# Attention, projection and ternary FFN with two layer norms: the five engines' orders written out piece by piece

### What is the reference?

```python
# x: 4 x 2048 x 256 float32, 16 heads of 16 columns
qkv = x @ W_attn + b_attn
q, k, v = jnp.split(qkv, 3, axis=-1)
att = jnp.einsum('bqhd,bkhd->bhqk', q, k) * scale / temperature
bias = slopes[:, None, None] * rel[None, :, :]
bias = jnp.where(causal[None, :, :], bias, -jnp.inf)
w = jax.nn.softmax(att + bias[None, :, :, :], axis=-1)
y = jnp.einsum('bhqk,bkhd->bqhd', w, v).reshape(Bc, Tc, Cc)
h = layernorm(x + y @ W_proj + b_proj)
scale = jnp.maximum(jnp.mean(jnp.abs(weight)), EPS)
w_ternary = jnp.clip(jnp.round(weight / scale), -1.0, 1.0)
out = layernorm(h + jnp.einsum('bsi,oi->bso', h, w_ternary * scale))
```

### Which lines change?

The rule, its constants and the table of assumed durations and dependencies go. Each engine's list is a string, one letter for a piece; the letter gives the kind, and the pieces of one kind come in their old order among themselves. The strings were found by a local search that moves single pieces. The pieces themselves, their waits and their buffers are the same functions as before; which ring bank a product gets, and so which earlier product it waits for, follows from the new list of TensorE.

```diff
-LATER = {
-    "mode": -100, "k": 350, "q": 650, "v": 600, "split": -1750, "evacuate": -100, "store": 3550, "k_load": 100, "q_load": -1100,
...
-def work():
...
-def plan(later_ns=LATER, told=None):
...
-            rank = at if told else at + later(name) + (later_ns["mode"] if turned else 0)
...
-ORDER, RING_ITEMS, PLANNED_NS = plan()
+WORK = {
+    "pe": {"k": "k", "q": "q", "w": "v", "s": "strips", "T": "total", "t": "turn", "c": "scores", "v": "values", "o": "turn_out", "Y": "y_turn", "y": "y", "H": "h_turn", "f": "f", "g": "carry0", "G": "carry1"},
+    "act": {"k": "evacuate_k", "q": "evacuate_q", "w": "evacuate_v", "m": "max_copy", "e": "exp", "o": "copy_out", "Y": "y_copy", "H": "h_copy"},
+    "dve": {"P": "prepare", "u": "split", "r": "reduce", "M": "magnitude", "m": "maximum", "l": "max_split", "T": "ternary", "d": "divide", "a": "add0", "n": "normalise0", "A": "add1", "N": "normalise1"},
+    "pool": {"u": "split", "l": "max_split", "b": "residual_bias", "d": "deviation0", "D": "deviation1"},
+    "sp": {"0": "load_w_k", "1": "load_x0", "2": "load_x0_queries", "3": "load_w_q", "4": "load_biases", "5": "load_x1", "6": "load_w_v", "7": "load_fixed_rows0", "S": "store", "8": "load_masks", "K": "k_load", "Q": "q_load", "x": "x_load", "9": "load_ffn", "m": "max_load", "i": "load_fixed_rows1", "j": "load_others", "z": "load_fixed_rows2", "b": "residual_load", "E": "load_fixed_rows3", "R": "result_store"},
+}
+IN_ORDER = {
+    "pe": ("kqkwwkqkwwssssswsTswstktqscsscsvcsvcvctssscvkvvstcscssscswscswscstvvsvscsoksqsvvovcoocsYYcyyskstvvscsscsvcsvsvvcscsvtcsv"
...
+           "HcfcvvcycYvcvvcovcvvcvcycfcvcvHcvcvvcvvvoHofYgYyfgyHGfHGf"),
...
+    "dve": ("PuuurrrrrrrrMrrrmlrrrrrmlTrrrrrrrrrrmlrrrrrrmlrrrrrrrrrrrrrrrrmrrrrrrrrrdrrrrrdddramarrrrrrrrrrrrrrrrmrrrrrrrrrrrrrrrrd"
...
+           "rrrrmAANNnnANaaAdnNnddANaAnaNAnNAN"),
+    "pool": ("uuuuuulbuudldubllllblldlllbdlDDDddDDdDdDD"),
+    "sp": ("01234567SS8KQx9SQSKmSmKiQmxSmQjSSmSKKQQzbmSSmKSQQmKKEmmmmmmbmmRRRRRRRR"),
+}
...
+def order_of(engine):
+
+    found = {work: [name for name in names if engine_of(name) in (None, engine)] for work, names in sequences().items()}
+    nth = dict.fromkeys(found, 0)
+    names = []
+    for code in IN_ORDER[engine]:
+        work = WORK[engine][code]
+        names.append(found[work][nth[work]])
+        nth[work] += 1
+    return names
...
+ORDER = {engine: order_of(engine) for engine in IN_ORDER}
```

More of the change, by code:

```diff
@@ L138 @@
 MAX_BUFFERS = 4
-LOADS = (("x0", 1, 2300, ()), ("w_k", 1, 1100, ()), ("biases", 2, 200, ()), ("w_q", 1, 1100, ()), ("x0_queries", 1, 1100, ()), ("w_v", 1, 1100, ()),
-         ("x1", 2, 3300, ()), ("masks", 3, 1400, ()), ("fixed_rows0", 4, 3300, ()), ("ffn", 1, 1100, ()), ("fixed_rows1", 4, 3300, ("store", "q", 1)),
-         ("others", 5, 4000, ("store", "k", 1, 1)), ("fixed_rows2", 4, 3300, ("k_load", 1, 1)), ("fixed_rows3", 4, 3300, ("k_load", 2, 1)))
-LATER = {
-    "mode": -100, "k": 350, "q": 650, "v": 600, "split": -1750, "evacuate": -100, "store": 3550, "k_load": 100, "q_load": -1100,
[L148 to L153, removed]
+LOADS = (("x0", 1), ("w_k", 1), ("biases", 2), ("w_q", 1), ("x0_queries", 1), ("w_v", 1), ("x1", 2), ("masks", 3), ("fixed_rows0", 4), ("ffn", 1), ("fixed_rows1", 4), ("others", 5), ("fixed_rows2", 4), ("fixed_rows3", 4))
 FIRST_CARRIED = (NCH - 1) * QT
-FINISH = ("carry", "y_turn", "y_copy", "y", "add", "normalise", "h_turn", "h_copy", "f")
-AHEAD = 6
-KIND_WINDOW = 6
 DVE_SPLITS = 1
 WARM_UP = 10
-PAUSE_NS, SLOW_NS = 2000, 3000
 def stack_half(g):
@@ L180, in pool_splits_max @@
     return UNITS[u][0] >= 1
[L183 to L192, removed]
-def work():
[L197 to L271, removed]
-    for r in range(NCH * QT):
-        c, late = r // QT, r >= QT
-        task(("y_turn", r), "pe", 215, [("divide", u) for u in range(GROUPS * c, GROUPS * (c + 1))] + ([("y_turn", r - 1)] if r else []), ring=[(("y_turn", r), ("y_copy", r))])
-        task(("y_copy", r), "act", 500, [("y_turn", r)] + ([("y", r - QT)] if late else []))
-        for k, kind in enumerate(("y", "f")):
-            if carried((kind, r)):
-                needed = [("h_turn", r)] if k else [("y_turn", r), ("residual_bias", c), ("f", r - QT)]
-                task(("carry", k, r), "pe", C * F32_NS, needed + ([("carry", k, r - 1)] if carried((kind, r - 1)) else []), ring=[((kind, r), ("normalise", k, r))])
-        own_bank = lambda kind, k: [] if carried((kind, r)) else [((kind, r), ("add", k, r))]
-        task(("y", r), "pe", CH * F32_NS, [("y_copy", r)] + ([("carry", 0, r)] if carried(("y", r)) else []) + ([("f", r - 2 * QT)] if r >= 2 * QT else []), ring=own_bank("y", 0))
-        task(("h_turn", r), "pe", 215, [("normalise", 0, r)], ring=[(("h_turn", r), ("h_copy", r))])
-        task(("h_copy", r), "act", 270, [("h_turn", r)] + ([("f", r - QT)] if late else []))
-        task(("f", r), "pe", CH * F32_NS, [("h_copy", r), ("ternary",)] + ([("carry", 1, r)] if carried(("f", r)) else []), ring=own_bank("f", 1))
-        for k in range(2):
-            before = [("add", k, r - 1)] if r else []
-            task(("add", k, r), "dve", 565 if carried(("y", r)) else 1020, [(("y", r), ("f", r))[k]] + ([("residual_bias", c)] if k == 0 else []) + before + ([("normalise", k, r - QT)] if late else []))
-            task(("deviation", k, r), "pool", 880, [("add", k, r)] + ([("deviation", k, r - 1)] if r else []))
-            task(("normalise", k, r), "dve", 320, [("deviation", k, r)] + ([("normalise", k, r - 1)] if r else [])
-                 + ([("result_store", r - QT) if k else ("add", 1, r - QT)] if late else []))
-        task(("result_store", r), "sp", 500, [("normalise", 1, r)] + ([("result_store", r - 1)] if r else []), count=1)
-    return tasks, ring_users
@@ L295, in plan @@
-def plan(later_ns=LATER, told=None):
-    tasks, ring_users = work()
-    def later(name):
-        last = "_last" if name[0] in FINISH and name[-1] >= FIRST_CARRIED else ""
-        return later_ns.get(name[0] + last, 0)
-    engines = ("pe", "act", "dve", "pool", "sp")
-    slow = 0.0
-    never = 1e12
-    ready = {}
-    ends, order, free = {}, {e: [] for e in engines}, dict.fromkeys(engines, 0.0)
-    starts = {}
-    wire = 0.0
-    waiting = {}
-    for name in tasks:
-        waiting.setdefault(name[0], []).append(name)
-    if told:
-        waiting = {e: list(told[e]) for e in engines}
-    ring = []
-    while any(waiting.values()):
-        best = None
-        for names in waiting.values():
-            for name in names[:1 if told else KIND_WINDOW]:
-                engine, ns, after, count = tasks[name]
-                if name not in ready:
-                    if not all(a in ends for a in after):
-                        continue
-                    ready[name] = max([ends[a] for a in after if tasks[a][0] != engine or engine == "sp"], default=0.0)
-                at = max(free[engine], ready[name])
-                if engine == "pe" and order["pe"] and mode(order["pe"][-1]) != mode(name):
-                    at = max(at, free["pe"] + LEAVE_NS[mode(order["pe"][-1])])
-                for y in range(len(ring), len(ring) + len(ring_users.get(name, ()))):
-                    at = max(at, ends.get(ring[y - RING][1], never) if y >= RING else 0.0)
-                turned = engine == "pe" and order["pe"] and mode(order["pe"][-1]) != mode(name)
-                rank = at if told else at + later(name) + (later_ns["mode"] if turned else 0)
-                if at < never and (best is None or rank < best[0]):
-                    best = (rank, at, name)
-        _, at, name = best
-        engine, ns, _, count = tasks[name]
-        if engine == "pe":
-            if at - free["pe"] > PAUSE_NS:
-                slow = SLOW_NS
-            halved = min(ns, slow / 2)
-            ns, slow = ns + halved, slow - 2 * halved
-        starts[name] = at
-        if count:
-            wire = max(wire, at + ISSUE_NS) + ns
-            free[engine] = at + count * ISSUE_NS
-            ends[name] = max(wire, free[engine]) + DMA_LAG_NS
-        else:
-            free[engine] = at + ns
-            ends[name] = at + ns + HANDOVER[engine]
-        order[engine].append(name)
-        for names in waiting.values():
-            if name in names[:KIND_WINDOW]:
-                names.remove(name)
-        ring += ring_users.get(name, [])
-    return (order, [item for item, _ in ring], max(ends.values())) if told is None else (starts, ends)
@@ L357 @@
-ORDER, RING_ITEMS, PLANNED_NS = plan()
+WORK = {
+    "pe": {"k": "k", "q": "q", "w": "v", "s": "strips", "T": "total", "t": "turn", "c": "scores", "v": "values", "o": "turn_out", "Y": "y_turn", "y": "y", "H": "h_turn", "f": "f", "g": "carry0", "G": "carry1"},
+    "act": {"k": "evacuate_k", "q": "evacuate_q", "w": "evacuate_v", "m": "max_copy", "e": "exp", "o": "copy_out", "Y": "y_copy", "H": "h_copy"},
[3 rows of a table added]
+}
+IN_ORDER = {
```

(58 more changed lines are left out.)

### What did one profiled run look like?

How to read it: one execution, slowest core, us unless ns; L and a number is a source line. 1 busy time by engine, 2 the same in 40 slices (tenths; PEclk the granted TensorE clock), 3 DMA queues, 4 the chain that set the end, 5 groups by cost and what they waited for, 6 DMA issues and landing times.

```text
span 314.2 us, 9063 instructions; the slowest of 8 cores (305.6 to 314.2 us)
## 1 busy us (share of the span) xinstructions
PE 277.5 (88%) x3438; PEld 143.6 (46%) x3438; DVE 225.9 (72%) x608; ACT 193.0 (61%) x394; POOL 54.2 (17%) x117
## 2 busy tenths in 40 slices
PE   7797398689597999997999999999999999999973
PEld 5464164336344454443444544354444444554542
DVE  0363633868447899998999999999999994242233
ACT  1556017445327777775767776877777778777720
POOL 0018104600155431000000010000003000222122
PEclk9799569959979999999999999999999999999998
DMA  5988959716995394871000000000001000000010
GB/s 139 233 237 156 320 133 189 174 58 172 204 170 143 107 253 129 183 155 19 3 3 4 2 3 2 1 4 2 3 4 33 5 2 3 2 19 33 20 35 33
DMA packets 31626, 26.64 MB, mean 85 GB/s; under 512 B 3040, under 2 KB 30176, under 8 KB 31584
## 3 DMA queue, kind: packets, MB, share of 16 engines
q1 hardware_dynamic: 31584, 26.06, 34.5%
HBM read 18.62 MB, written 7.34 MB: 83 GB/s over the span
## 4 chain that ended last, share of the span: by engine, by line
PE 49%; SPq 14%; DMA 13%; DVE 10%; issue 6%; ACT 5%; POOL 1%; POOLq 0%; ACTq 0%; DVEq 0%
PE p_score L760 15%; PE p_out L787 14%; PE p_ring L735 7%; SPq L630 6%; DMA k_parts<-parts 6%; DVE strip_max L1019 5%; PE p_ring L796 4%; DMA x<-in_x 3%; PE p_ring L706 2%; SPq L650 2%; DMA q_stack<-q_parts 2%; PE p_ring L716 2%; DVE unused L1027 2%; PE p_ring L836 1%; ACT probs L911 1%
## 5 line engine op out<-in xcount | busy, mean ns | idle before, releaser
L911 ACT ACTIVATE probs<-p_score 128x512 f32<-128x512 f32 (+1 forms) x288 | 150.5, 571 | 57.0 <-PE p_score L760 37.4
L1019 DVE TENSOR_REDUCE strip_max<-p_ring 128x1 f32<-128x512 f32 x192 | 118.4, 683 | 8.0 <-PE p_ring L735 7.3
L760 PE MATMUL p_score<-q_stack,k_stack 64*128 64x256 bf16 (+3 forms) x1280 | 88.0, 257 | 3.1 <-DMA q_stack<-max_t 1.4
L787 PE MATMUL p_out<-probs,v_ext 128*17 128x256 f32 (+3 forms) x1280 | 85.1, 355 | 0.2 <-ACT probs L911 0.2
L1027 DVE CUSTOM_DVE_ANT_0 unused<-p_ring,late_strip 128x256 bf16<-128x256 f32 (+1 forms) x128 | 64.3, 553 | 23.0 <-PE p_ring L735 22.5
L735 PE MATMUL p_ring<-k_stack,q_stack 64*128 64x512 bf16 (+1 forms) x320 | 59.6, 370 | 12.7 <-DMA q_stack<-q_parts 4.1
L760 PEld LDWEIGHTS p_score<-q_stack,k_stack 64*128 64x128 bf16 x1280 | 48.1, 95 | 40.0 <-ACT probs L911 29.5
L735 PEld LDWEIGHTS p_ring<-k_stack,q_stack 64*128 64x128 bf16 x320 | 16.8, 93 | 48.3 <-issue 15.2
L787 PEld LDWEIGHTS p_out<-probs,v_ext 128*17 128x17 f32 x1280 | 24.5, 96 | 31.3 <-issue 15.1
L558 POOL CAST max_parts<-neg_max 128x8 bf16<-128x8 f32 x12 | 2.3, 189 | 122.7 <-DVE neg_max L1038 122.7
L766 PE MATMUL p_score<-ident,late_keys 64*128 64x64 bf16 x256 | 21.2, 193 | 0.0
(11 more groups left out here) (71 smaller groups left out, 209.6 us busy)
## 6 DMA issues: line engine op xcount, KB each, us to landing
k_stack<-k_parts SPq DMA_DIRECT2D x32, 192.0 KB, 5.2
k_parts<-parts SPq DMA_DIRECT2D x8, 512.0 KB, 5.9
q_stack<-q_parts SPq DMA_DIRECT2D x32, 96.0 KB, 4.6
x_keys_t<-in_x_t SPq DMA_DIRECT2D x4, 512.0 KB, 6.2
k_stack<-in_k_fixed SPq DMA_DIRECT2D x8, 256.0 KB, 6.9
q_parts<-parts SPq DMA_DIRECT2D x8, 256.0 KB, 5.8
x_queries_t<-in_xq_t SPq DMA_DIRECT2D x4, 256.0 KB, 7.2
q_stack<-in_q_fixed SPq DMA_DIRECT2D x8, 128.0 KB, 7.0
```

The lines of the kernel that those rows point to most:

```text
L760: last[e] = pe.matmul(banks[e][:, at:at + cols], k_stack[half_rows(e), half, jj, i * P:(i + 1) * P], q_stack[half_rows(e), half, c, jj, q0 ...
L787: mm = pe.matmul(p_out[j * OUT_ROWS:j * OUT_ROWS + VALUE_COLS, q0:q0 + cols], v_ext[:, i, g * HG + j], probs[n % PROB_SLOTS][:, at:at + co ...
L911: act.activation(probs[n % PROB_SLOTS][:, first:first + cols], p_score[m % SCORE_SLOTS][:, 0:cols], ACT.Exp).then_inc(exp_done, 1)
L1019: dve.tensor_reduce(dst, p_ring[:, SLOT[item]], AX.X, ALU.max).then_inc(strips_free, 1)
```

### How long did it take before?

| what | before |
| --- | --- |
| time, median of 3 runs | 317.52 us (316.88 to 318.56) |
| time of the profiled execution | 316.01 us |
| span of its slowest core (of all cores) | 314.2 us (305.6 to 314.2) |
| TensorE matmul (PE) busy | 277.5 us, 88% |
| VectorE (DVE) busy | 225.9 us, 72% |
| ScalarE (ACT) busy | 193.0 us, 61% |
| GpSimd (POOL) busy | 54.2 us, 17% |
| granted TensorE clock, mean of the slowest core | 0.952 |

### Did it help?

New time over old: 0.9724, so faster.

The kernel with the written-out lists takes 308.69 us (308.01 to 309.17, 4 runs), against 317.2 us for the kernel before beside it. The ratio is 0.9724, with a 95% interval of 0.9687 to 0.9762: 2.8% or 8.5 us faster. The profiled execution took 309.17 us, its slowest core 307.4 us (all cores: 298.6 to 307.4).

A forecast was written before the change was run, and what follows sets the result against it. It took TensorE, busy 39.70 of 40 us between 200 and 240 us with VectorE beside it, as leaving gains only at both ends: 317.5 - 3 (start) - 2 (end) = 312.5 us, range 307 to 318 us.

The forecast's parts named there:

- its two terms: Gains at both ends of the kernel: 3 us in the first 40 us and 2 us after 300 us.
- The new order takes issues out of the start's chain: 3 us: First 40 us: masks, FFN weights and half the query loads issued later, about 3.6 us of issuing out, counted as 3 us.
- that case: At the start, VectorE's split may end just after the first store's slot comes free; with later biases, 3 us counted.
- Its other half: At the start, the first key-part store's transfer, 8.12 us, gets less company; no separate size given.
- Between 120 and 300 us nothing is to be gained: Middle of the kernel: TensorE busy 39.70 of 40 us between 200 and 240 us, so no gain counted.
- At the end, 2 us by interleaving and by moving FFN products into gaps: After 300 us: deviations hide behind other rows' sums, two FFN products fill TensorE's gaps behind the last value product; 2 us.
- a place of harm: 40 to 120 us: 4 us more waits on late transfers, nothing won at start, 319.5 us; slower by over 0.5%: 0.13.

### Why was the prediction right in its direction and wrong in its places?

I predicted 312.5 us (307 to 318) and measured 308.69 us. The direction held and the time is in the range, but the sum was 5 us where 8.5 us came, and neither of its two terms is where the time was won.

**The main cause.** TensorE waits less between 60 and 95 us, at three places where its fixed list stood in front of something late. With the new lists up to 95 us and the old ones behind, the mean span of a core (over all cores and runs, here called the mean core) was 303.8 us; before it was 310.6 us, and with all lists new 302.8 us. In the trace of the kernel with the new lists up to 95 us 4.7 us of the gain lie between 60 and 100 us, and 1.4 us behind 270 us, where the order is the old one; no run explains these 1.4 us. The places seem to depend on each other. With the new lists up to 62 us alone a wait of 2.26 us at 60 us was gone, yet the ratio to the kernel before was 1.0003 and the mean core gained only 1.2 us (standard error 0.5): TensorE was ready for the first transpose of attention results 3.0 us earlier and stood there longer, 3.57 for 2.19 us, since the loads that it needs (the float identity and the residual rows, on one semaphore) landed only 1.4 us earlier. With these loads issued earlier in the old lists the mean core gained 1.8 us, with both changes 4.5 us, 1.5 us more than the sum (standard error 0.8). Issuing them two stores later in the new kernel cost it 3.4 us (0.7). That the wait for these loads costs time is shown by moving it out and back; which move took away the wait at 60 us is not. Between both changes together (305.4 us) and the new lists up to 95 us (303.8 us) I can show a reason only in the trace: a strip waits 2.07 us for ScalarE's evacuation of the queries at 92 us in the old lists and 0.28 us in the new ones, where score and value products stand between; no run isolates that.

**"The new order takes issues out of the start's chain: 3 us."** This step failed. The masks and FFN weights did go behind the first stores, but the first store of key parts went out at 15.4 us for 13.7 before (mean over the cores): SyncE had issued its loads by 9.4 us on the slowest core and stood for VectorE's split. The prediction named that case and took off only 0.6 us for it and for the later biases. Its other half came true: the store's transfer took 4.9 us for 8.2 and landed 1.6 us earlier. That was lost again: the issues of the masks (1.6 us on the slowest core) now stand between the stores and the loads of the stacks, so the last load of the query stack went out only 0.5 us earlier, and it took 7.3 us for 6.0 until it landed (9.42 for 6.53 on the slowest cores). The first strip began 0.8 us later (33.3 for 32.5 us). Up to 60 us TensorE spent 29.0 us on something other than its columns at full clock, before 28.9. I had taken issue time off a chain without asking whether the split and the next transfer on it would end sooner.

**"Between 120 and 300 us nothing is to be gained."** Nearly right: the new lists behind 95 us gave 0.8 us (standard error 0.7) on the old start and 1.0 us (0.8) on the new one. In the trace TensorE loses 1.7 us less between 180 and 270 us and 1.0 us more between 100 and 180 us; that its 29 fewer changes between kinds of products are the reason for the first was not tested.

**"At the end, 2 us by interleaving and by moving FFN products into gaps."** The mechanism is in the trace: of the closing rounds of sum, deviation and normalisation some no longer wait for their deviation (0.57 us from sum to normalisation in one, 1.7 us in the last). Its size is not clear of noise: with the old order behind 270 us alone the mean core was 303.8 us against 302.8 us (standard error 0.9). From the last value product to the end it takes 17.1 us now and 16.2 us before, but two FFN products and two transposes, 2.6 us of columns, have moved behind that point.

**What the prediction left out.** It named no wait between 40 and 120 us as a gain, though the profile of the kernel before shows them. TensorE was busy 33.86 of 40 us from 40 to 80 us and 33.75 from 80 to 120 us, and its page lists 3.8 us of waiting for the residual rows:

```profile
40.00:80.00 40.00, 33.86 (x363) 20.22 (x364) 25.57 (x88) 19.17 (x41) 8.78 (x9) 0.85 0.65 142
80.00:120.00 40.00, 33.75 (x386) 17.12 (x385) 28.46 (x88) 23.02 (x49) 15.59 (x26) 0.96 0.75 176
```

```profile
L836 PE MATMUL p_ring<-ident_f,out_sb 128*128 128x128 f32 x32 | 6.8, 299 | 5.0 <-DMA x<-in_x 3.8
```

It mentioned the stretch only as a place of harm. That is the mis-sized term: zero, where nearly all of the gain was made. That the time fell into the range all the same is luck: 3 us were counted at the start, which gave nothing, and none where the new lists up to 95 us gave 6.8 us.

**The half clock.** Behind some of the waits the trace shows the granted clock at 0.5 of full speed, 1.2 GHz, and the matmuls of the next pieces take nearly twice as long: 3.56 us for a key projection behind a wait of 3.76 us, 1.88 us behind one of 0.98 us. The kernel before had such a stretch of 6.8 us on every core, beginning between 57 and 63 us, at the wait for the third transpose of maxima; at the wait for the residual rows three of the six cores that waited show one. From 60 to 100 us 8.9 us lay at half clock on the average core, 7.6 us with only the loads early, 6.0 us with only the new lists up to 62 us, 2.6 us with both and 2.6 us in the new kernel. Half of the difference of 6.3 us, some 3 us, is my estimate of what it gave back. By the Trainium skill, page "TensorE: Matmul & The Clock Gate", section "What's actually happening", the throttled state is the default and activity releases it; the trace agrees in that the clock falls behind idle time of TensorE and comes back while it works.

**GpSimd stood in the same wait.** In the old lists both additions of the output bias to the residual rows stand ahead of the first split of maxima of the second chunk. GpSimd waited 22.45 us for the rows with the maxima behind it (kernel before, core 5):

```profile
83.23 2.49 POOL L960 TENSOR_TENSOR x<-x,b_proj 128x512 f32<-128x512 f32 x2 [22.45 <-DMA x<-in_x]
85.67 0.19 POOL L558 CAST max_parts<-neg_max 128x8 bf16<-128x8 f32 x1
```

In the new lists the split comes first (the same core):

```profile
79.23 0.19 POOL L454 CAST max_parts<-neg_max 128x8 bf16<-128x8 f32 x1 [8.69 <-PE p_ring L612]
...
82.29 1.27 POOL L856 TENSOR_TENSOR x<-x,b_proj 128x512 f32<-128x512 f32 x1 [2.05 <-DMA x<-in_x]
```

By the Trainium skill, page "TensorE: Matmul & The Clock Gate", the table at its top, the queues of ScalarE, VectorE and GpSimd are strictly first in, first out; the rows agree. The first scores of the second chunk start at 86.7 us in the new kernel and at 94.6 us before, and they are work that fills TensorE's waits. But GpSimd's wait was not what held them: with only the loads early the split of these maxima ended at 79.4 us for 85.1 before (mean over the cores), and the scores still began at 93.2 us, because TensorE's old list has the transpose of the maxima as late as before. In the kernel before TensorE does not stand idle ahead of that transpose on any core. That the earlier scores helped is argued from the trace and was not tested alone.

### What carries over to other kernels?

A fixed order loses where an engine stands in front of something late, and a win ahead of such a place is worth little until the place itself is passed (here a wait of 2.26 us taken out gave 1.2 us): look for the waits in a row, and ask of each gain where the next fixed landing is. Two waits in series are best taken out together, since a test of either alone can undersell both. When orders are changed as a whole, cut them at a time, run new-then-old and old-then-new, and only then look for single pieces; a piece that has moved far (here a projection, by 11.6 us) can be one without weight.

### What did the runs show of the hardware that I had not expected?

Issuing the same transfers can take quite different times. Eight loads of the key stack took SyncE 8.2 us on average right behind the residual loads in the kernel before (5.33 to 10.92 us over the cores), and 6.1 us (5.59 to 6.59) where the residual loads had gone out 7.7 us earlier. That the transfers queued ahead are the reason is not tested. One core of each, the first from the kernel before:

```profile
75.17 10.27 SPq L630 DMA_DIRECT2D k_stack<-k_parts  x8
```

```profile
75.53 5.94 SPq L526 DMA_DIRECT2D k_stack<-k_parts  x8
```

And the delay of a landing is not that of its issue. From the issue of the last residual rows to their landing it took 7.8 us on average in the kernel before and 4.9 us with the loads issued early there; 6.0 us in the new kernel and 7.5 us with the loads behind two more stores. There they went out 0.8 us later and landed 2.3 us later.
